# Combining stage of a graph layer without GpSimd: bias in the projection, statistics shared with ScalarE

## What was changed

The graph bias is no longer added by GpSimd in `combine`. It is loaded in the first stage, split in a high and a low part, and added by two more products per tile in the projection (one row of ones times one row of bias), into the same bank as the projected nodes. The attention weights of a node sum to one, so the bias arrives once in each node. In `combine` GpSimd does nothing. VectorE divides a block straight into `mixed`, does both the gain and the sum, and takes the final mean and variance for 2 tiles of each block; for the 5 others ScalarE takes them with two passes that accumulate along the row (a scaled copy, then a square of the difference from the mean). Work on three blocks is interleaved: in turn s the first statistics of block s, the joining and final statistics of block s-1, and the last root and shift of block s-2.

```diff
+                bias_part = sp("bias_part", [1, 2, QKV0], F32R)
+                one_r = sp("one_r", [1, P], F32R)
...
+        bias = sb("bias", [1, QKV0])
...
+            act.dma_start(bias[:, 0:D], gnn_bias.rearrange("(a d) -> a d", a=1)).then_inc(s_w, 16)
...
-            nc.vector.memset(ones[:], 1.0)
+            nc.vector.memset(bias[:, D:], 0.0)
+            link(nc.vector.memset(ones[:], 1.0))
+            nc.vector.tensor_copy(one_r[:], ones[0:1, :])
...
             link(nc.vector.tensor_copy(w_part[:, 0, :, :], w[:]))
             nc.vector.tensor_tensor(w_part[:, 1, :, :], w[:], w_part[:, 0, :, :].bitcast(F32), ALU.subtract)
+            link(nc.vector.tensor_copy(bias_part[:, 0, :], bias[:]))
+            nc.vector.tensor_tensor(bias_part[:, 1, :], bias[:], bias_part[:, 0, :].bitcast(F32), ALU.subtract)
 
...
                     pe.wait_ge(s_xl, s * SUP + (g + 1))
+                    for part in range(2):
+                        nc.tensor.matmul(bank[2 + a][:, 0:QKV0], one_r[:], bias_part[:, part, :], start=(part == 0),
+                                         stop=False)
                     for out, columns in ((bank[2 + a], slice(0, QKV0)), (bank[4 + a], slice(QKV0, QKV0 + 3 * MHID))):
                         for k in range(2):
                             for m, (xp, wp) in enumerate(PARTS):
                                 last = nc.tensor.matmul(out[:, 0:columns.stop - columns.start], xnT[:, g, xp, k, :],
-                                                        w_part[:, wp, k, columns], start=(k == 0 and m == 0),
+                                                        w_part[:, wp, k, columns],
+                                                        start=(k == 0 and m == 0 and columns.start > 0),
                                                         stop=(k == 1 and m == 2))
...
-        gain = sb("gain", [P, 2, D])
+        OWN = 2
+        gain = sb("gain", [P, 1, D])
         zero2 = sb("zero2", [P, 2])
         shift_sum = sb("shift_sum", [P, 1])
         mixed = sb("mixed", [P, 2, SUP, D])
         rden = sb("rden", [P, T, H])
...
             def divide(s):
-
                 z = acc[:, tiles(s), 0:D].rearrange("p t (h c) -> p t h c", c=C)
-                V.tensor_tensor(z, z, rden[:, tiles(s), :].unsqueeze(3).to_broadcast([P, SUP, H, C]), ALU.mult
-                                ).then_inc(s_den, 1)
-
-            def variance(s, n):
-                view = mixed[:, s % 2, :, :] if n == 0 else acc[:, tiles(s), 0:D]
+                link(V.tensor_tensor(mixed[:, s % 2, :, :].rearrange("p t (h c) -> p t h c", c=C), z,
+                                     rden[:, tiles(s), :].unsqueeze(3).to_broadcast([P, SUP, H, C]), ALU.mult))
+
+            def statistics(s):
                 for g in range(SUP):
-                    done = V.bn_stats(bn[:, n, g, :], view[:, g, :])
+                    done = V.bn_stats(bn[:, g, :], mixed[:, s % 2, g, :])
                 link(done)
                 for g in range(SUP):
-                    done = V.bn_aggr(mv[:, s * SUP + g, n, :], bn[:, n, g, :])
+                    done = V.bn_aggr(mv[:, s % 2, g, :], bn[:, g, :])
                 link(done)
-                var = mv[:, tiles(s), n, 1]
+                var = mv[:, s % 2, :, 1]
                 V.tensor_scalar(var, var, LN_EPS, None, ALU.add).then_inc(s_var, 1)
 
-            def scale_shift(s, n):
-                m, r = mv[:, tiles(s), n, 0], mv[:, tiles(s), n, 1]
-                dve.wait_ge(s_dev, place[s, n])
+            def scale_shift(s):
+                m, r = mv[:, s % 2, :, 0], mv[:, s % 2, :, 1]
+                dve.wait_ge(s_dev, s + 1)
                 link(V.reciprocal(r, r))
-                if n == 1:
-                    V.tensor_copy(stats[:, tiles(s), :], mv[:, tiles(s), 1, :])
-                V.scalar_tensor_tensor(out=shift[:, tiles(s), n], in0=m, scalar=-1.0, in1=r, op0=ALU.mult,
-                                       op1=ALU.mult).then_inc(s_shift, 1)
+                V.scalar_tensor_tensor(out=shift[:, s % 2, :], in0=m, scalar=-1.0, in1=r, op0=ALU.mult, op1=ALU.mult
+                                       ).then_inc(s_shift, 1)
+
+            def join(s):
+                dve.wait_ge(s_normed, s + 1)
+                V.tensor_tensor(mixed[:, s % 2, :, :], mixed[:, s % 2, :, :], gain[:].to_broadcast([P, SUP, D]),
+                                ALU.mult).then_inc(s_gained, 1)
+                dve.wait_ge(s_gained, s + 1)
+                V.tensor_tensor(acc[:, tiles(s), 0:D], mixed[:, s % 2, :, :], qkv[:, tiles(s), MHID:3 * MHID], ALU.add
+                                ).then_inc(s_z, 1)
+
+            def own_statistics(s):
+                dve.wait_ge(s_z, s + 1)
+                for g in range(OWN):
+                    done = V.bn_stats(bn_out[:, g, :], acc[:, s * SUP + g, 0:D])
+                link(done)
+                for g in range(OWN):
+                    done = V.bn_aggr(stats[:, s * SUP + g, :], bn_out[:, g, :])
+                link(done)
+
+            def out_variance(s):
+                own, rest = slice(s * SUP, s * SUP + OWN), slice(s * SUP + OWN, (s + 1) * SUP)
+                V.tensor_scalar(stats[:, own, 1], stats[:, own, 1], LN_EPS, None, ALU.add)
+                dve.wait_ge(s_square, s + 1)
+                V.tensor_scalar(stats[:, rest, 1], stats[:, rest, 1], 1.0 / D, LN_EPS, ALU.mult, ALU.add
+                                ).then_inc(s_out_var, 1)
+
+            def out_shift_of(s):
+                m, r = stats[:, tiles(s), 0], stats[:, tiles(s), 1]
+                dve.wait_ge(s_out_dev, s + 1)
+                link(V.reciprocal(r, r))
+                V.scalar_tensor_tensor(out=out_shift[:, tiles(s)], in0=m, scalar=-1.0, in1=r, op0=ALU.mult,
+                                       op1=ALU.mult).then_inc(s_out, 1)
 
             V.memset(zero2[:], 0.0).then_inc(s_zero, 1)
-            link(V.reciprocal(rden[:, tiles(0), :], acc[:, tiles(0), D:ROW]))
-            divide(0)
-            link(V.reciprocal(rden[:, SUP:, :], acc[:, SUP:, D:ROW]))
-            divide(1)
-            dve.wait_ge(s_par, 32)
-            for s in range(NS + 1):
+            link(V.reciprocal(rden[:], acc[:, :, D:ROW]))
+            dve.wait_ge(s_par, 16)
+            for s in range(NS + 2):
                 if s < NS:
-                    dve.wait_ge(s_biased, s + 1)
-                    variance(s, 0)
-                    if s + 2 < NS:
-                        divide(s + 2)
-                    scale_shift(s, 0)
-                if s >= 1:
-                    dve.wait_ge(s_z, s)
-                    variance(s - 1, 1)
-                    scale_shift(s - 1, 1)
+                    divide(s)
+                    statistics(s)
+                if 1 <= s <= NS:
+                    join(s - 1)
                 if s < NS:
-                    dve.wait_ge(s_normed, s + 1)
-                    V.tensor_tensor(mixed[:, s % 2, :, :], mixed[:, s % 2, :, :],
-                                    gain[:, 1:2, :].to_broadcast([P, SUP, D]), ALU.mult).then_inc(s_scaled, 1)
-                if s == NS - 1:
-                    dve.wait_ge(s_scaled, NS)
-                    V.tensor_tensor(acc[:, tiles(s), 0:D], mixed[:, s % 2, :, :], qkv[:, tiles(s), MHID:3 * MHID],
-                                    ALU.add).then_inc(s_z, 1)
+                    scale_shift(s)
+                if 1 <= s <= NS:
+                    own_statistics(s - 1)
+                if s >= 2:
+                    out_variance(s - 2)
+                    out_shift_of(s - 2)
...
         @block.scalar
         def _(act):
-            for s, n in turns:
-                var = mv[:, tiles(s), n, 1]
-                act.wait_ge(s_var, place[s, n])
+            def deviations(s):
+                var = mv[:, s % 2, :, 1]
+                act.wait_ge(s_var, s + 1)
                 nc.scalar.activation(var, var, ACT.Sqrt).then_inc(s_dev, 1)
-                act.wait_ge(s_shift, place[s, n])
-                if n == 0:
-                    for g in range(SUP):
-                        t = s * SUP + g
-                        done = nc.scalar.activation(mixed[:, s % 2, g, :], mixed[:, s % 2, g, :], ACT.Identity,
-                                                    bias=shift[:, t, 0:1], scale=mv[:, t, 0, 1:2])
-                    done.then_inc(s_normed, 1)
+
+            def normalize(s):
+                act.wait_ge(s_shift, s + 1)
+                for g in range(SUP):
+                    done = nc.scalar.activation(mixed[:, s % 2, g, :], mixed[:, s % 2, g, :], ACT.Identity,
+                                                bias=shift[:, s % 2, g:g + 1], scale=mv[:, s % 2, g, 1:2])
+                done.then_inc(s_normed, 1)
+
+            def means(s):
+                act.wait_ge(s_z, s + 1)
+                for t in act_tiles(s):
+                    done = nc.scalar.activation(junk[:, 0, t % SUP - OWN, :], acc[:, t, 0:D], ACT.Copy, scale=1.0 / D,
```

(69 more changed lines are left out.)

## The program it belongs to

```python
    # graph attention: xl = layernorm(x) @ W, 8 heads of 32; alpha = softmax over the edges of a node
    msgs = xl[src] * alpha[:, :, None]
    out = jax.ops.segment_sum(msgs, dst, num_segments=n).reshape(n, H * C) + bias
    mu = jnp.mean(out, axis=-1, keepdims=True)
    var = jnp.var(out, axis=-1, keepdims=True)
    gnn = (out - mu) / jnp.sqrt(var + EPS) * gamma + beta
...
x = x + gnn + mix          # mix: linear attention of 4 heads on layernorm(x)
y = layernorm(x)           # its mean over all 6250 nodes picks 2 of 8 experts
...
h = jax.nn.gelu(jnp.einsum('nd,edf->enf', xf, W1) + b1[:, None, :], approximate=False)
out = jnp.einsum('ne,end->nd', w_dense, y).reshape(B, S, D)
x = x + _layer_norm(out + y, gamma, beta)
```

## The kernel as it stood

| what | us |
|---|---|
| median of 3 runs (lowest, highest) | 2797.38 (2796.01, 2799.93) |
| the profiled execution: time, span | 2787.67, 2785.9 |
| projection, 52 to 199 us: PE busy, of 147.00 (granted TensorE clock 0.88) | 113.15 |
| combining, 2286 to 2409 us: DVE busy, of 123.00 | 105.72 |
| the same: ACT busy, POOL busy | 28.47, 56.67 |
| the same: gathering mean and variance of one tile (L1222), mean | 0.153 |

### Its profile

One profiled execution on the slowest core, in us unless ns is written; L12 is line 12 of the kernel. 1 busy time (PEld: TensorE's weight loads), 2 busy tenths in 40 slices (PEclk: granted clock), 3 DMA queues, 4 the chain that ended last, 5 costly groups with the idle time before them and its releaser, 6 DMA issues. The chain is left out here.

```text
span 2785.9 us, 52575 instructions
## 1 busy us (share of the span) xinstructions
PE 2222.5 (80%) x11230; PEld 1776.2 (64%) x11231; DVE 1911.5 (69%) x5278; ACT 1442.1 (52%) x4412; POOL 1754.8 (63%) x1701
## 2 busy tenths in 40 slices
PE   3777888888888888888887887888888862569987
PEld 2766666666665666666665665666666652568887
DVE  6756766777776666666777777766666679667674
ACT  2345455555556666666655555555555532234353
POOL 4326677777777777777777777777777755341110
PEclk9887789888899998888889889898888875589999
DMA  4333333333343433333444444443333330000000
GB/s 116 120 116 101 93 100 106 106 107 105 105 109 108 109 108 108 103 108 106 120 117 119 121 118 122 118 111 108 106 108 108 103 76 0 25 14 27 13 26 27
DMA packets 122306, 259.04 MB, mean 93 GB/s; under 512 B 33497, under 2 KB 69538, under 8 KB 122243
## 3 DMA queue, kind: packets, MB, share of 16 engines
q0 software_dynamic: 79248, 222.60, 29.3%
q1 hardware_dynamic: 36738, 32.79, 3.7%
q10 hardware_dynamic: 6256, 2.90, 0.4%
HBM read 238.77 MB, written 21.01 MB: 93 GB/s over the span
## 5 line engine op out<-in xcount | busy, mean ns | idle before, releaser
L724 POOL DMA_INDIRECT ed_rows<-xl_dram,ed_idx x1616 | 1543.6, 955 | 550.1 <-issue 459.7
L1125 PE MATMUL bank<-ed_rows,ed_hot 128*128 128x264 f32 x3232 | 1123.8, 475 | 322.8 <-DVE acc L977 322.1
L1125 PEld LDWEIGHTS bank<-ed_rows,ed_hot 128*128 128x128 f32 x3232 | 628.0, 223 | 536.7 <-DVE acc L977 403.1
L977 DVE TENSOR_TENSOR acc<-acc,bank 128x264 f32 x1616 | 690.5, 427 | 178.6 <-PE bank L1125 135.5
L971 DVE TENSOR_TENSOR ed_rows<-ed_rows,bank 128x512 f32<-128x512 f32 x808 | 551.9, 683 | 365.0 <-issue 317.8
L779 ACT COPY ed_hotT<-bank 128x512 f32<-128x512 f32 x404 | 236.4, 585 | 768.5 <-PE bank L1108 768.5
L1115 PEld LDWEIGHTS bank<-node_logit,ed_hotT 128*128 128x128 f32 x3232 | 456.9, 214 | 133.5 <-issue 120.3
L792 ACT ACTIVATE ed_apart<-iota_row,dst_loc 128x128 f32<-128x128 f32 x1616 | 516.3, 394 | 0.3
L1115 PE MATMUL bank<-node_logit,ed_hotT 128*128 x3232 | 469.0, 279 | 6.2 <-DVE ed_rows L971 1.0
L1108 PE MATMUL bank<-ident,ed_hot 128*128 128x128 f32 x1616 | 297.1, 316 | 2.8 <-ACT ed_hot L796 2.8
L1108 PEld LDWEIGHTS bank<-ident,ed_hot 128*128 128x128 f32 x1616 | 246.9, 167 | 72.9 <-issue 24.1
(11 more groups left out here) (255 smaller groups left out, 1757.7 us busy)
## 6 DMA issues: line engine op xcount, KB each, us to landing
ed_rows<-xl_dram,ed_idx POOLq DMA_INDIRECT x1616
ed_base<-base_dram SPq DMA_DIRECT2D x24, 256.0 KB
xl_dram<-acc SPq DMA_DIRECT2D x6, 924.0 KB
base_dram<-xin SPq DMA_DIRECT2D x6, 896.0 KB, 6.2
out<-ex_res SPq DMA_DIRECT2D x6, 896.0 KB, 4.1
xin<-in_x SPq DMA_DIRECT2D x4, 896.0 KB, 5.0
xin<-in_x ACTq DMA_DIRECT2D x2, 896.0 KB, 8.3
xl_dram<-acc SPq DMA_DIRECT2D x1, 792.0 KB
```

Source lines behind the costliest of these rows:

```text
L724: nc.gpsimd.indirect_dma_start(out=rows[:, m, :], out_offset=None, in_=xl_dram, in_offset=bass.IndirectOffsetOnAxis(ap=idx[:, m:m + 1], ax ...
L977: V.tensor_tensor(into, into, bank[m % 2][:, 0:ROW], ALU.add).then_inc(s_added, 1)
L1125: nc.tensor.matmul(bank[m % 2][:, 0:ROW], hot[:, u, m, :], rows[:, 4 * u + m, :], start=True, stop=True).then_inc(s_sum, 1)
```

## Measured

The kernel now needs 0.68% more time.

| | us |
|---|---|
| before, median of 8 runs (lowest, highest) | 2797.04 (2792.17, 2801.64) |
| after, median of 8 runs (lowest, highest) | 2815.94 (2808.14, 2822.87) |
| ratio, with 95% interval | 1.0068 (1.0052 to 1.0083) |
| profiled execution after: time, span | 2815.62, 2813.7 |

What follows compares the result with a forecast made beforehand. Combining was taken as bound by the loop between VectorE and its helpers, with engines taking turns after the change. 2797.4 + 14 (combining) + 11 (projection) = 2822 us, range 2806 to 2837 us.

Steps and rivals of the forecast that it cites:

- Engines that take turns: Combining: ScalarE starts its means only after VectorE's about 9.4 us, and VectorE's last step waits for ScalarE's last root.
- The length of a turn: Combining: a turn was put at 9.4 + 10 + 0.5 = about 20 us, against 15.7 us before.
- ScalarE's share: Combining: ScalarE's work per turn, 2.7 + 3.6 + 3.5 + 0.2 = 10 us, overlapped only by 0.9 us.
- The end of the stage: Combining: five or six longer turns, with shorter first and last turns, make the stage end about 14 us later.
- GpSimd's part: Combining: without GpSimd the shift falls from 3.69 to 0.17 us, and VectorE's own work per block to about 11.4 us.
- The projection: Projection: two more products per tile, 0.3 us times 49 = 15 us, partly hidden in stalls, leaving 11 us.
- The quarter: Projection: PE is busy 113 of 147 us, so its stalls behind VectorE take in about a quarter of the 15 us.
- preparing the bias: Before the projection: the small preparation of the bias hides in waits for the gathered edge indices, adding nothing.
- The other side: Combining: ScalarE's passes pipeline or overlap VectorE, turn 14 us or less, projection 5 us, time 2788 us; faster 0.07.

## Afterwards

### Why the prediction was right

The kernel took 2815.94 us instead of 2797.04 us, 0.7% more; forecast were 2822 us and a range of 2806 to 2837 us. The direction and the two stages that pay for it were right; that the total came within 6 us owes something to luck, as the combining stage was put 6 us too high and the projection 3 to 6 us too low. The main cause in the combining stage is the order of the instructions: VectorE stood 6.63 us in each of five turns for ScalarE's last root of an older block. With nothing moved but that one VectorE step, to a turn later, the kernel took 2785.67 us, 30 us less, and was 0.4% faster than before the change. The other cause is the bias products in the projection: without them the kernel took 2799.87 us, 16 us less.

- **Engines that take turns.** The prediction read from the diff that VectorE divides, takes statistics and joins, that only then ScalarE can start its means (the first pass of its statistics), and that VectorE's last step of a turn waits for ScalarE's last root. This was right: the trace shows ScalarE starting less than 0.1 us behind the join, and VectorE standing until that root. VectorE was busy 10.8 us and ScalarE 8.3 us in a turn of 17.7 us. That it was the order and not the amount of work is shown by the moved step, with which the same busy times fit in a turn of 10.99 us.
- **The length of a turn.** The prediction said about 20 us, and it was 17.72 us, against 15.73 us before the change. The mis-sized term is ScalarE's share, forecast at 10 us and measured at 8.1 us. It took a mean for 0.5 us and a square for 0.7 us, adding part of the 0.2 us for reading the accumulator to each; they came every 0.40 us and 0.49 us, the read mostly hidden. With all ten of these passes of a block gone and their work on VectorE, the turn fell to 13.58 us and the kernel took 2797.54 us. In this order VectorE was not the engine to relieve; with the step moved it would be, as its own 10.7 us of work then fill the turn.
- **The end of the stage.** The prediction had the stage 14 us longer by the turns alone, and it was 8.2 us longer (131.3 against 123.1 us). Five full turns cost 2 us each, not 4, or 10 us in all. It left out a cost at the end: the last two blocks are handed to TensorE 0.84 us apart, so TensorE sums 14 tiles and not 7 after VectorE is done, and the wait there grew from 7.08 to 12.22 us. What is left, about 7 us less by difference, is put down to the short first and last turns, for which the prediction had taken off 7 to 12 us (five or six turns of 4.3 us more, less 14 us); no run took it apart.
- **GpSimd's part.** The prediction said that the shift, a small VectorE step, stretches while GpSimd works: it took 3.69 us beside it. After the change each took 0.17 us, and VectorE's work in a turn came to 10.8 us (forecast 11.4 us). The Trainium skill, in VectorE: DVE Perf Modes, section "Two Vector instructions with no wait between them", says that an instruction with two tensor inputs in SBUF reads one of them through an interface that GpSimd shares. The trace agrees for two kinds of step that began or ran beside GpSimd: the shift, with two such inputs, lasted until GpSimd's instruction ended, and the statistics of seven tiles, with one, took 2.38 us both before and after. But the number of inputs is not all that counts. Before the change the addition of a constant to seven elements, with one input, took 0.88 us beside GpSimd and 0.17 us without it. And a division with two inputs that began 0.14 us ahead of GpSimd's instruction kept its 2.01 us, while GpSimd's took 5.69 us instead of 3.95 us: of such a pair the later one was held up. So the gain that the change was built on was real, 3.5 us in a turn; the wait of 6.63 us ate it.
- **The projection.** The prediction said 15 us of added products (its 0.29 us at the granted clock of 0.88 would make 16 us), a quarter of them hidden, 11 us net. Measured was 13.7 us between the traces before and after, and 16.5 us in two further traces with the same projection; without the bias products the kernel took 16 us less. Both halves were mis-sized. A tile became 0.62 us longer where it said 0.3 us, 30 us over 49 tiles; and TensorE's waits behind VectorE fell from 35.5 to 20.6 us, so about half of it was hidden and not a quarter. The quarter was the share of the stage in which TensorE was idle, which doesn't tell how much of added work falls into that time. The two errors nearly cancel, so the net figure alone doesn't vouch for the steps. The missing 0.3 us per tile is the one-row form of the product: with the same products over 128 rows, 127 of them zero, a tile became only 0.24 us longer, and the kernel took 2807.18 us, 8.8 us less. The Trainium skill, in TensorEngine Tiling (Array Packing), section "Key Properties", says that changing the tiling mode drains TensorE. Whether weights of one row count as another mode no run here shows; what the trace shows would fit it: the load of the one-row weights began only 0.17 us after the loads before it had ended, and that of the 128-row weights ran while the transposes did. That each one-row product also follows the one before more slowly is read from the same traces (0.44 us for two, against 0.33 us); why that is was not tried. That preparing the bias costs nothing was right: TensorE's first product of the stage came at 47.73 us, at 47.83 us before.
- **The other side.** The faster case was forecast for overlapping engines: a turn of 14 us or less, 14 us or more off the stage, 5 us for the projection, and 2788 us. The moved step made the engines overlap: a turn of 10.99 us, 21 us off the stage, and 2785.67 us, with all of the projection's cost still in it.

What stays open is a few microseconds. The two stages add 13.7 + 8.2 = 22 us, and the medians differ by 19 us. Without the bias products 8 us should have been left, and 3.9 us were. In the same way every one of the five kernels with the change took 3 to 6 us less, against the kernel before, than its stages say. The traced execution of the kernel before was 9 us under its median; if that lay in the edge phase, whose code the change doesn't touch, this phase is about 5 us shorter with the change. The granted clock over a whole execution was also higher with it: a median of 0.860 in eight executions after and 0.848 in 26 of the kernel before, whose traced one had 0.857. That this is the cause was not tried.

### What to carry to other kernels

When work of several blocks is interleaved over two engines, write down for each wait of an engine what the other must have done in its own program order before it can answer. A small step at the end of a turn that waits for the other engine's last step makes the turn nearly the sum of both engines' work, however little that step does itself; issue it one turn later, where nothing needs its result sooner. Before moving work to an idle engine, look whether the engine that waits would wait for that work too: here taking ten passes off ScalarE and giving them to the busier VectorE made a turn 4.1 us shorter. And work added to an engine that also waits for another may be partly hidden in its waits, here by half, so price it by the change of the waits as well as by its duration.

### What the runs showed of the hardware

- A product with one row of weights was not cheaper than one with 128: 0.44 us for two of 272 columns against 0.33 us, and 0.31 us instead of 0.13 us from the start of the transposes ahead to the start of the first of them.
- An accumulating pass of ScalarE over 128x256 cost no more here than a plain one: a square with its bias from a tile came every 0.49 us, as the passes of the normalization did (seven in 3.44 us), although the 0.18 us read of the accumulator stands behind each.
- VectorE and GpSimd held each other up, and the one that began later paid: a shift of seven elements took 3.69 us instead of 0.17 us behind GpSimd's addition, and GpSimd's addition 5.69 us instead of 3.95 us behind VectorE's division of 2.01 us.
